# A head's sums in a bank of their own, left rows straight from 32-bit products, and a new order of the work

**Trace summary.** How to read it: one execution, slowest core, us unless ns; L and a number is a source line. 1 busy time by engine, 2 the same in 40 slices (tenths; PEclk the granted TensorE clock), 3 DMA queues, 4 the chain that set the end, 5 groups by cost and what they waited for, 6 DMA issues and landing times.

```text
span 133.2 us, 3052 instructions; the slowest of 8 cores (131.4 to 133.3 us)
## 1 busy us (share of the span) xinstructions
PE 109.4 (82%) x1106; PEld 83.4 (63%) x1106; DVE 110.0 (83%) x320; ACT 82.4 (62%) x159; POOL 32.7 (25%) x62
## 2 busy tenths in 40 slices
PE   0686999999999999999998789998864999589500
PEld 0324867977867699677875248884341978579400
DVE  0259999999999997699967999989988767596992
ACT  4168996053921649999215699914699956979000
POOL 6850720050004003000032304252060504002241
PEclk9999999999999999999999955999999599959965
DMA  4899995960000000000000000000000000000104
GB/s 116 124 290 254 360 271 126 210 182 0 0 0 5 0 2 0 0 0 5 0 7 0 0 0 0 5 5 0 0 0 2 0 5 5 5 0 0 44 0 118
DMA packets 5839, 7.13 MB, mean 54 GB/s; under 512 B 403, under 2 KB 4160, under 8 KB 5824
## 3 DMA queue, kind: packets, MB, share of 16 engines
q1 hardware_dynamic: 5824, 6.93, 19.7%
HBM read 6.41 MB, written 0.52 MB: 52 GB/s over the span
## 4 chain that ended last, share of the span: by engine, by line
PE 60%; ACT 15%; DVE 11%; issue 5%; DMA 4%; POOL 1%; SPq 1%; POOLq 1%; DVEq 0%; ACTq 0%
PE gat_ps L558 10%; PE gat_ps L549 8%; PE bank_c L416 5%; ACT big L932 5%; PE bank_b L386 4%; DMA consts<-in_consts 4%; PE bank_b L330 2%; DVE early L1387 2%; PE bank_b L332 2%; PE bank_b L331 2%; ACT early L924 2%; ACT w_hi L816 2%; PE bank_d L403 1%; PE bank_d L405 1%; PE bank_d L404 1%
## 5 line engine op out<-in xcount | busy, mean ns | idle before, releaser
L1084 POOL TENSOR_SCALAR rs<-mv 128x1 f32<-128x1 f32 (+3 forms) x14 | 4.0, 286 | 62.4 <-DVE mv L1311 62.4
L558 PE MATMUL gat_ps<-early,big 128*128 128x66 f16 x512 | 17.0, 193 | 0.0
L558 PEld LDWEIGHTS gat_ps<-early,big 128*128 128x128 fp8e5 x512 | 16.2, 97 | 0.6 <-issue 0.5
L549 PE MATMUL gat_ps<-early,minus_mask 128*128 128x132 f16 x128 | 12.5, 266 | 3.2 <-DVE early L1387 2.8
L549 PEld LDWEIGHTS gat_ps<-early,minus_mask 128*128 128x128 fp8e5 x128 | 10.8, 120 | 5.2 <-issue 4.9
L1395 DVE TENSOR_TENSOR big<-big,mask 128x512 uint32<-128x512 uint32 x16 | 10.6, 686 | 1.3 <-ACT big L932 1.3
L1086 POOL TENSOR_TENSOR rs<-rs,mhalf 128x1 f32<-128x1 f32 (+3 forms) x14 | 11.2, 799 | 1.2
L932 ACT ACTIVATE big<-gat_ps,pb 128x512 fp8e5<-128x512 f32 x16 | 9.7, 692 | 1.9 <-PE gat_ps L527 1.9
L1092 POOL TENSOR_TENSOR early<-early 128x512 f32<-128x512 f32 x4 | 4.9, 1229 | 18.2 <-ACT early L916 18.2
L932 ACT ACTIVATE big<-bank_d,pb 128x512 fp8e5<-128x512 f32 x12 | 7.6, 709 | 0.9 <-PE bank_d L527 0.8
L416 PE MATMUL bank_c<-big,early 128*128 128x512 f32 x16 | 7.7, 605 | 0.0
(11 more groups left out here) (333 smaller groups left out, 314.7 us busy)
## 6 DMA issues: line engine op xcount, KB each, us to landing
big<-in_adjT SPq DMA_DIRECT2D x2, 1024.0 KB, 13.2
l_w<-in_l_w SPq DMA_DIRECT2D x2, 640.0 KB, 6.5
wf<-in_weights SPq DMA_DIRECT2D x2, 576.0 KB, 10.3
early<-in_xT SPq DMA_DIRECT2D x2, 256.0 KB, 4.8
wf<-in_weights SPq DMA_DIRECT2D x1, 512.0 KB, 9.1
out<-early SPq DMA_DIRECT2D x4, 128.0 KB, 1.8
wf<-in_weights SPq DMA_DIRECT2D x1, 192.0 KB, 3.1
consts<-in_consts SPq DMA_DIRECT2D x1, 137.0 KB, 5.3
```

What stands on the lines that cost most here:

```text
L549: pe.matmul(sums, m.minus_mask[:, jt, it * P:(it + 1) * P], part[:, jt, :, HC:XY], start=(jt == 0 and k == 0), stop=False, skip_group_chec ...
L558: mm = pe.matmul(gat_ps[:, it, h * XY:(h + 1) * XY], m.s[:, h, jt, it * P:(it + 1) * P], part[:, jt, h, :], start=False, stop=(jt == NT - ...
```

**Starting point.**

- time, median of 2 runs: 135.08 us (134.36 to 135.8)
- profiled execution's own time: 135.12 us
- its span, first to last instruction, slowest core: 133.2 us
- TensorE busy: 109.4 us, 82%
- VectorE busy: 110.0 us, 83%
- ScalarE busy: 82.4 us, 62%
- GpSimd busy: 32.7 us, 25%
- chain that ended last: PE 60%, ACT 15%, DVE 11%, issue 5%, DMA 4%

**Computes.**

```python
# layer 0: convolutions + distance-weighted messages into a GRU cell
x = layernorm(x + L0(x, adj))
# layer 1 (layer 3 is alike, without the edge term and the leaky output)
h = x @ W.T; s_left, s_right = h . wl, h . wr                  # per head
attn = softmax(leaky(s_left[i] + s_right[j] + adj*we) masked, over j)
x = layernorm(x + leaky(x + attn @ h + bias))
x = layernorm(x + L2(x, adj))    # L2 is zero outside nodes 0..24
x = layernorm(x + L3(x, adj))
```

**Change tried.** Four parts:

- In three of the four attention stages (`ROWLESS`: g1/1, g3/0, g3/1) each head's left row is one 32-bit product of a widened weight with turned x (`left_direct`). Before, one 32-bit product gave all heads, ScalarE rounded it, VectorE formed the rest, and one rounded product for each head (`left_row`) spread it.
- For graph 1, heads 0 to 2 stay in `gat_ps`, and head 3 has its sums in `bank_a`. VectorE finishes the three heads and the fourth apart (`share`), where before it finished tiles apart. The mask pass of head 3 is 32 products more (`last_mask_sums`).
- Outside tile 0, the norms behind layers 1 and 2 become one, with a combined factor (`rstd_of_both`); the second norm of the three tiles is gone.
- The rounding of the values is cut into two halves, and the order is changed on every engine, in layer 0 too.

```diff
+LAST_BANK_FREE = (2, 0)
+ROWLESS = [(0, 1), (1, 0), (1, 1)]
+WIDE_AT, WIDE_OPS = {0: 0, 1: 4}, 2
-        ln2, ln3 = Norm("ln2", (rest, first)), Norm("ln3", ...)
+        ln2, ln3 = Norm("ln2", (first,)), Norm("ln3", ...)
+            def share(self, c, k):
+                if c == 0:
+                    return slice(self.after.parts[k].start, self.after.parts[k].stop), slice(0, H)
+                return slice(0, NT), (slice(0, H - 1), slice(H - 1, H))[k]
+            def left_direct(g, c, h, bank):
+                pe.wait_ge(wide_ready, WIDE_OPS)
+                pe.wait_ge(g.xt_ready, NT * (c + 1))
+                pe.matmul(bank, left_wide[:, WIDE_AT[g.l] + h, :], graphs[c].xt, start=True, stop=True).then_inc(g.arow_done, 1)
...
+                heads = H - c
...
+            def last_mask_sums(g):
+                m = graphs[1]
...
+                for it in range(NT):
+                    for jt in range(NT):
+                        for k, part in enumerate((m.xy_lo, m.xy_hi)):
+                            pe.matmul(bank_a[:, it * XY + HC:(it + 1) * XY], m.minus_mask[:, jt, it * P:(it + 1) * P], part[:, jt, H - 1, HC:XY],
+                                      start=(it == 0 and jt == 0 and k == 0), stop=False, skip_group_check=True)
...
@@ TensorE, g1 of graph 1
-            left_scores(g1, 1, bank_a)
+            left_direct(g1, 1, 0, bank_a)
             turn_max(g1, 1, bank_b)
...
-            left_row(g1, 1, 0, bank_a)
...
@@ TensorE, end of the list
+            left_direct(g3, 1, 2, bank_c)
+            pe.wait_ge(g3.t_ready, 3)
+            left_direct(g3, 1, 3, bank_d)
+            last_mask_sums(g3)
+            mask_sums(g3, 1, 0)
+            mask_sums(g3, 1, 2)
+            mask_sums(g3, 1, 3)
             mask_sums(g3, 1, 1)
...
             head_sums(g3, 1, 1)
             head_sums(g3, 1, 0)
             head_sums(g3, 1, 2)
-            head_sums(g3, 1, 3, last=True)
+            head_sums(g3, 1, 3)
@@ ScalarE
+            def widen_left():
+                act.wait_ge(gp_step, 1)
+                act.activation(left_wide[:, 0:4, :], gpf[:, 0, D + 0:D + 4].unsqueeze(2).to_broadcast([P, 4, P]), ACT.Copy).then_inc(wide_ready, 1)
+                act.activation(left_wide[:, 4:8, :], gpf[:, 1, D + 0:D + 4].unsqueeze(2).to_broadcast([P, 4, P]), ACT.Copy).then_inc(wide_ready, 1)
-            def round_xy(g, c):
+            def round_xy(g, c, side):
...
-            left_hi(g3, 1, bank_a)
+            steep_scores(g3, 1, 0, bank_a, 0, 2)
+            steep_scores(g3, 1, 0, bank_a, 2, NT)
             exps(g3, 1)
@@ GpSimd
+            def rstd_of_both(ln, b, k):
...
+                pool.tensor_scalar(graphs[b].rs[:, part], graphs[b].mv[:, part, 1], 1.0 + EPS, EPS * EPS, ALU.mult, ALU.add).then_inc(ln.ve, 1)
...
@@ VectorE
-            norm_apply(ln1, 0, 1, agg_tile(0), graphs[0].x1)
-            x1_stats(0, 0)
+            x1_stats(0)
+            norm_apply(ln1, 0, 1, agg_tile(0), graphs[0].x_in)
...
-            norm_apply(ln2, 0, 0, x1_tile(0), graphs[0].x_in)
...
-            left_lo(g3, 1, bank_a)
             relative(g3, 1, bank_d)
...
+            norm_moments(ln3, 0, 1)
             mask_steep(g3, 1, 3)
-            norm_moments(ln3, 0, 1)
-            norm_apply(ln3, 0, 0, agg_tile(0), graphs[0].agg)
             negatives(g3, 1, 0)
...
             norm_moments(ln3, 1, 1)
+            norm_apply(ln3, 0, 0, agg_tile(0), graphs[0].agg)
             norm_apply(ln3, 0, 1, agg_tile(0), graphs[0].agg)
```

More of the change, by code:

```diff
@@ L212, in tiles @@
             def tiles(self, b, k):
-                return NT * b + sum(len(part) for part in self.parts[:k + 1])
+                return sum(map(len, self.parts)) * b + sum(len(part) for part in self.parts[:k + 1])
             def count(self, b, k):
@@ L219, in build_program @@
         ln0, ln1 = Norm("ln0", (whole,)), Norm("ln1", (first, rest))
-        ln2, ln3 = Norm("ln2", (rest, first)), Norm("ln3", (range(NT // 2), range(NT // 2, NT)))
+        ln2, ln3 = Norm("ln2", (first,)), Norm("ln3", (range(NT // 2), range(NT // 2, NT)))
         class Attention:
@@ L241, in __init__, with row_stage @@
                          "neg_ready num_ready rden_ready agg_ready y_ready").split()))
+            def row_stage(self, c):
+                return sum((self.l, k) not in ROWLESS for k in range(c + 1))
             def built(self, c, h):
@@ L251, in thresholds_of, with normed, summed @@
                 return 2 * sum(self.thresholds[:c]) + (k + 1) * self.thresholds[c]
-            def normed_to(self, c, t):
-                return NT * c + self.turned_at.index(t) + 1
+            def normed(self, c, t):
+                if self.before is ln2:
+                    return (ln2.out, c + 1) if t in first else (ln1.out, NT * c + t + 1)
+                return self.before.out, NT * c + self.turned_at.index(t) + 1
             def turned_to(self, c, t):
                 return NT * c + self.turned_at.index(t) + 1
+            def share(self, c, k):
+                if c == 0:
+                    return slice(self.after.parts[k].start, self.after.parts[k].stop), slice(0, H)
+                return slice(0, NT), (slice(0, H - 1), slice(H - 1, H))[k]
+            def summed(self, c, k):
+                return self.after.tiles(0, k) if c == 0 else NT + (H - 1, H)[k]
             def compared(self, c, h):
@@ L543, in mask_sums @@
                     before, graph = (g, 0) if c == 1 else (g1, 1)
-                    part = [it in tiles for tiles in before.after.parts].index(True)
+                    part = [it in tiles for tiles in before.after.parts].index(True) if graph == 0 else 0
                     pe.wait_ge(before.num_ready, before.after.count(graph, part))
-                sums = gat_ps[:, it, 0:H * XY].rearrange("p (h e) -> p h e", h=H)[:, :, HC:XY]
+                heads = H - c
+                sums = gat_ps[:, it, 0:heads * XY].rearrange("p (h e) -> p h e", h=heads)[:, :, HC:XY]
                 for jt in range(NT):
                     for k, part in enumerate((m.xy_lo, m.xy_hi)):
-                        pe.matmul(sums, m.minus_mask[:, jt, it * P:(it + 1) * P], part[:, jt, :, HC:XY],
+                        pe.matmul(sums, m.minus_mask[:, jt, it * P:(it + 1) * P], part[:, jt, 0:heads, HC:XY],
                                   start=(jt == 0 and k == 0), stop=False, skip_group_check=True)
+            def last_mask_sums(g):
+                m = graphs[1]
+                pe.wait_ge(minus_ready, 2)
+                pe.wait_ge(g.hi_ready, 4)
+                pe.wait_ge(g.lo_ready, 4)
+                pe.wait_ge(g.steep_ready, g.steep(1, LAST_BANK_FREE[g.l]))
+                for it in range(NT):
[3 more added lines that the diff above has]
+                                      start=(it == 0 and jt == 0 and k == 0), stop=False, skip_group_check=True)
             def head_sums(g, c, h, last=False):
@@ L755, in _ @@
             head_sums(g1, 1, 2)
-            head_sums(g1, 1, 3, last=True)
+            last_mask_sums(g1)
+            head_sums(g1, 1, 3)
             transpose_x(g3, 0, 1, 4, bank_c)
@@ L919, in exps @@
                 act.activation(m.r[:, :, :], m.t[:, :, :], ACT.Exp, scale=-0.8).then_inc(g.exp_ready, 1)
-            def round_xy(g, c):
-                act.wait_ge(g.xw_ready, c + 1)
-                act.wait_ge(g.yw_ready, c + 1)
-                act.activation(graphs[c].xy_hi, graphs[c].xy, ACT.Copy).then_inc(g.hi_ready, 1)
+            def round_xy(g, c, side):
+                part = slice(side * HC, (side + 1) * HC)
+                act.wait_ge((g.xw_ready, g.yw_ready)[side], c + 1)
+                act.wait_ge(g.exp_ready, 3 * c + 1 + side)
+                act.activation(graphs[c].xy_hi[:, :, :, part], graphs[c].xy[:, :, :, part], ACT.Copy).then_inc(g.hi_ready, 1)
             def steep_scores(g, c, h, bank, lo, hi):
@@ L1084, in rstd @@
                 pool.tensor_scalar(graphs[b].rs[:, part], graphs[b].mv[:, part, 1], EPS, None, ALU.add).then_inc(ln.ve, 1)
+                pool.wait_ge(ln.ve, ln.count(b, k))
+                pool.tensor_tensor(graphs[b].rs[:, part], graphs[b].rs[:, part], mhalf[:, part], ALU.pow).then_inc(ln.rs, 1)
+            def rstd_of_both(ln, b, k):
+                part = slice(ln.parts[k].start, ln.parts[k].stop)
+                pool.wait_ge(ln.moments, ln.tiles(b, k))
+                pool.tensor_scalar(graphs[b].rs[:, part], graphs[b].mv[:, part, 1], 1.0 + EPS, EPS * EPS, ALU.mult, ALU.add).then_inc(ln.ve, 1)
                 pool.wait_ge(ln.ve, ln.count(b, k))
@@ L1382, in weight_x, with split_xy @@
                                   m.xy[:, :, :, DH:HC].to_broadcast([P, NT, H, DH]), ALU.mult).then_inc(g.xw_ready, 1)
-            def split_xy(g, c):
+            def split_xy(g, c, side, at):
                 m = graphs[c]
-                dve.wait_ge(g.hi_ready, c + 1)
-                dve.tensor_tensor(m.xy_lo.rearrange("p t h e -> p (t h e)"), m.xy.rearrange("p t h e -> p (t h e)"),
```

(47 more changed lines are left out.)

428 lines of the change are left out of this document (206 added, 222 removed).

**Effect.** New time over old: 1.0238, so slower.

| | before | after |
|---|---|---|
| median of the timed runs | 135.63 us (134.36 to 137.78) | 138.78 us (137.75 to 139.53) |
| ratio, 95% interval | | 1.0238 (1.0193 to 1.0283) |
| span of the profiled core | 133.2 us | 136.8 us |
| mean granted TensorE clock of the eight cores | 0.926 to 0.952 | 0.954 to 0.965 |

A forecast was written before the change was run, and what follows sets the result against it. TensorE was taken to bound the kernel up to about 68 us, hand-overs between engines the later part. Gains of 3.0, 1.4 and 1.5 us less costs of 1.2 and 0.7 gave 4.0 us, so 131.1 us, range 127.5 to 134.8.

The forecast's parts named there:

- Up to 68 us the change is mostly order, so nothing, give or take 1 us.: Start to about 68 us: TensorE busy in nearly every slice with the same work, so no change, give or take 1 us.
- The direct row saves 1.0 us in each of three stages, and the longer products cost 1.2 us in all.: Three later attention stages: dropping rounding, rest and spreading product saves 3.0 us; longer rows put 1.2 us on the path.
- Direct rows in layer 3: Layer 3's two attention stages: each counted, like g1/1, as saving 1.0 us by the first left row's shorter chain.
- The second norm of three tiles goes: 1.4 us.: Norm behind layer 2: statistics and most scaling of three tiles go, 0.7 us for each of two graphs, 1.4 us.
- Three heads finish while the fourth is summed: 1.5 us less at the end.: End of the span, graph 1: three heads finish during the fourth's sums, leaving short operations and the same statistics; 1.5 us less.
- The mask pass of the fourth head: Head 3's mask pass at two places: 32 products more each, less narrower mask passes, 0.7 us on the path for both.
- The way named to the other side: TensorE's 4 us more fall wholly on the path and layer 0's new order opens a wait: 135.5 us or more.

**Why the prediction was wrong.**

The prediction was 131.1 us, 4.0 us less than before. The kernel takes 138.78 us, 3.15 us more than before's 135.63. The main cause is the new order of the three lists up to the end of the first attention stage (layer 1 of graph 0): with that order put back the time falls by 2.6 to 3.7 us.

- **"Up to 68 us the change is mostly order, so nothing, give or take 1 us."** This is the step that failed. VectorE takes up the first attention sums at 74.3 us instead of 68.3. With only this order put back the time fell from 138.78 to 136.21 us, and in a variant with the old order of the second attention stage from 139.57 to 135.84 us. Put alone into the kernel before, it took that from 135.46 to 141.32 us. So it costs 2.6 to 3.7 us of the changed kernel, and 5.9 us in the kernel before, where nothing later wins any of it back. The forecast reasoned that TensorE was nearly always busy there and had the same work. But from 60 to 70 us it is now idle for 3.1 us instead of 0.5. Its list has products that wait for y, the end of the GRU of graph 1, ahead of the mask pass of graph 0 (a wait of 2.73 us). VectorE's list has the rest of the values, which the mask pass needs, behind that same GRU (66.8 us instead of 61.4). By these times moving the products alone would have won little; that wasn't run. Over the eight cores some 2.4 us of the lateness are there before the stage begins, from the order of layer 0, and some 3 us come inside it. Which of layer 0's steps make the first part stays open. A kernel with the old order inside the stage and the new one in layer 0 took 140.44 us, but its mixed lists opened a wait of 2.44 us of their own, so it doesn't tell the two parts' costs.
- **"The direct row saves 1.0 us in each of three stages, and the longer products cost 1.2 us in all."** This missed in the second attention stage (layer 1 of graph 1). With both old orders, the kernel with rounded rows there took 133.81 us and the one with 32-bit rows 135.84 us: a cost of 2.0 us where a net gain of 0.6 us was forecast (1.0 less a third of 1.2). The first scores do come 2.8 us sooner, but the head sums come 3.1 us later, with three more 32-bit rows in TensorE's list. Their price was forecast at 1.12 us. Two of them took 1.9 to 2.1 us, at a granted clock of 0.50 to 0.52 between 75 and 85 us. The kernel before had a granted clock of 0.71 and 0.60 in these two windows of 5 us, and the forecast used the price at full clock. Not all of the 2.0 us is the rows' own: the same edit took away a wait of TensorE for VectorE (1.07 us against 0.39) just ahead of the low clock. And in the changed kernel itself two of its three rows took about what was forecast (1.13 and 1.02 us) and one 1.88 us.
- **Direct rows in layer 3.** With the rounded path in all three later stages, in the changed kernel's own order, it took 149.21 us, 10.4 us more, with the clock at 0.72 to 0.77 from 90 to 120 us (1.00 in the changed kernel). In that order direct rows pay, but the lists had been written for them. From the first scores of layer 3 of graph 0 to the last product it is 29.3 us before, 28.9 us after, and 30.0 us in the 133.81 us kernel, which has layer 3's direct rows: no shorter stretch is seen. What they are worth in the old order wasn't run, and no run put the order of layer 3 back.
- **"The second norm of three tiles goes: 1.4 us."** It is gone (VectorE's busy time is 4.3 us lower), and from the sums of the second attention stage to the first scores of layer 3 it is 5.8 us instead of 6.9, in the changed kernel and in the 133.81 us one alike. That is 1.1 us in the right place, but no run isolated the norm from the direct rows, and VectorE now takes up three heads at once where it took one tile.
- **"Three heads finish while the fourth is summed: 1.5 us less at the end."** It gave nothing: 8.2 us from the last product to the end of the span, before and after. The timeline of the changed kernel shows why:

```profile
127.49 1.13 PE L597 MATMUL bank_a<-early,big 128*128 128x66 f16 x32
127.69 0.57 DVE L1468 TENSOR_TENSOR early<-gat_ps,r 128x396 f32<-128x396 f32 x1 [0.62 <-PE gat_ps L597]
...
128.79 0.28 DVE L1468 TENSOR_TENSOR early<-bank_a,r 128x132 f32<-128x132 f32 x1
...
130.99 0.49 DVE L1360 BATCH_NORM_STATS2 stats<-early 128x6 f32<-128x128 f32 x2
```

And that of the kernel before:

```profile
127.22 0.49 DVE L1306 BATCH_NORM_STATS2 stats<-early 128x6 f32<-128x128 f32 x2
...
128.53 0.48 DVE L1306 BATCH_NORM_STATS2 stats<-early 128x6 f32<-128x128 f32 x2
```

The fourth head's sums are only 1.13 us, and when they end at 128.62 us VectorE has begun only the second operation of the three heads. The first statistics need all four heads and start 2.4 us behind the last product. Before, the work was split by tiles: two tiles were finished whole, and their statistics started 2.1 us behind the last product, with the other two tiles' division behind them.

- **The mask pass of the fourth head** was forecast at 0.7 us on the path; no run isolated it.
- **The way named to the other side** was that TensorE's 4 us more fall on the path and the new order opens a wait in layer 0, 135.5 us or more. The half about the order came true in kind, with a part of the wait in layer 0 and a part behind it, but slower had been given one chance in ten. The half about TensorE did not: its busy time rose by 0.4 us only, at a higher mean clock.

The runs make a chain from before to after. All parts but the two orders and the rows of the second attention stage, with the new order of layer 3 among them, are worth 1.9 us (135.77 to 133.81 us, ratio 0.9858, interval 0.9803 to 0.9912). The forecast had 3.4 us for them (2.0 for two stages of rows, 1.4 norm, 1.5 end, less 0.8 and 0.7). Then come 2.0 us for the rows of that stage with the wait beside them, 3.7 us for the early order, and 0.8 us back for the new order of that stage (139.57 to 138.78 us, within the noise): -1.9 + 2.0 + 3.7 - 0.8 = +3.0 us. That this is near the 3.15 us measured proves nothing, since each link starts where the last one ends. What it shows is the size of each miss against the forecast: 3.7 us for the early order, 2.6 us for the rows of one stage, 1.5 us for the rest, with the 0.8 us back on the other side.

**What to carry to other kernels.**

Where engines execute lists in the order written, a new order is a change like any other, with a price that the sum of busy times doesn't show. For each moved operation ask what it waits for and what stands behind it in the same list, on every engine that feeds the same product. Take the price of a product from the clock of the stretch in which it will run, and a hop that goes from a chain is a gain only if what takes its place doesn't delay the next user of that engine. Splitting the last work gives time only if the first operation that needs all parts comes sooner.

**What the runs showed of the hardware.**

- A 32-bit product of 128x512 costs TensorE 0.86 us at full clock: in the changed kernel two rows follow one another so in a stretch with clock 1.00.

```profile
114.18 1.02 PE L545 MATMUL bank_a<-xt,left_wide 128*128 128x512 f32 x2
115.04 1.02 PE L545 MATMUL bank_b<-xt,left_wide 128*128 128x512 f32 x2
```

  The Trainium skill, page "FP8 and Floating Point Precision", section "TensorE Precision Notes", has true 32-bit products take four passes through the array. By that count four times 512 columns at 2.4 GHz come to 0.853 us, an estimate. The trace agrees with its 0.86 us.

- The clock falls to its lower level for whole stretches, and each product there takes about twice as long. The same row was 1.02 us at granted clock 1.00 and 2.08 us at 0.50, which is 1.2 of 2.4 GHz. The Trainium skill, page "TensorE: Matmul & The Clock Gate", section "What's actually happening", has these two levels follow how busy TensorE has been. The trace agrees as far as it goes. In the kernel with both old orders and 32-bit rows TensorE had waited 1.07 us for VectorE just before 73.5 us. In the one with rounded rows it had waited twice, 0.39 and 0.43 us, around the same time. At 75.2 us the same product of layer 2 then took 1.92 us in the first and 1.05 us in the second.
- One edit moved the clock over 30 us. With the rounded path in three stages it was 0.72 to 0.77 from 90 to 120 us (1.00 in the changed kernel), and the mean clock of the eight cores was 0.869 to 0.898, against 0.954 to 0.965 without it. How much of the 10.4 us is the clock and how much the waits of the longer path stays open.
